# The carried attention state stored as two 64x64 blocks per pair of heads, without its zero blocks

## The chip, the cores and the metric

The kernel runs on one core of one Trainium2 chip (trn2). The metric is the device time of one execution in microseconds (us); the time before is the median of three runs. One further execution was recorded by the hardware profiler, and all rows below come from it. The engines are TensorE (PE, with its weight loads shown apart as PEld), VectorE (DVE), ScalarE (ACT), GpSimd (POOL) and SyncE (SP), which issues most of the DMAs.

## The reference, cut to what matters

Two layers run over 16 sequences of 512 tokens of width 128. Layer 0 is a selective state-space mixer followed by a sign-weight feed-forward; layer 1 is a gated linear attention with 16 heads of width 64 followed by a mixture of 8 experts. The change touches only the recurrence of the attention:

```python
def step(s, inp):                      # s: [batch, head, 64, 64]
    qi, ki, vi, gi = inp
    s = jnp.exp(gi)[:, :, None, None] * s + ki[..., :, None] * vi[..., None, :]
    o = jnp.einsum('bhk,bhkv->bhv', qi, s)
    return (s, o)
```

## The kernel before, in words

Everything is float32 except masks. A sequence has 512 tokens in four chunks of 128 (`TILES`). The attention works on pairs of heads: a head is 64 wide, so that a pair fills the 128 partitions, the even head in partitions 0 to 63 and the odd one in 64 to 127. Eight pairs make two groups of four (`f` = 0, 1). Within a chunk the attention is computed as a masked score matrix; between chunks the state carries what came before.

The kernel is one software pipeline over rounds (`rounds`): in each round one sequence `n` enters the front (input turn, convolution, parameters), the sequence before it, `i`, runs the state-space scans and the feed-forward, and the one before that, `j`, the attention; the experts' bookkeeping of `j - 1` goes on beside it. A round is written out as eight units that project queries, keys and gates (`project(u, j)`), and then eight stages `h` = 0 to 7 with `c, f = divmod(h, 2)`: chunk `c`, group `f`. Each engine runs its own list in a fixed order; semaphores join them.

On PE a stage `h` is: `update(h)` (keys by values into bank `U{f}_{c}`, for c < 3), then `front(h + 1)` (values, gates in even chunks, turned keys, masks `D`, `scores`), then work of the other two sequences, in stages 2, 4 and 6 `project_out`, and last `outputs(h)`. `outputs` fills the PSUM bank `o_banks[:, f]`. Before the change it has, for c > 0, four matmuls of `state` (128x128 per pair) by the decayed queries `qd` (L874), and then eight of `v` by the masked scores `S` (L879), one per head, whose outputs lie in partitions 0 to 63 or 64 to 127. `scores` (L828, L829) has eight matmuls that contract over 64 partitions, the even heads over rows 0 to 63 into one bank and the odd ones over rows 64 to 127 into another.

PSUM is a ring of six banks handed out in the fixed order of `ring_uses`. A PE block waits until the use before it in its bank is drained (`fill`). In a stage with an odd next chunk the order is U, v, kT, D, D, S, S, so that the second score bank of `front(h + 1)` is the bank of `U{f}_{c}` again: `scores` waits until DVE has taken that update (`add_update`, L1589 and L1591). In a stage with gates in front of it the second mask bank (L814) is that bank instead.

The state is kept per pair as a 128x128 block: the even head's 64x64 block upper left, the odd head's lower right, zeros in the two others. The zeros are written once at the start by a memset. DVE's `add_update` takes the update in two instructions, one per half of the partitions; the first raises `state_first_half`, the second frees the bank. For c = 0 these are copies (L1591), for c = 1 and 2 adds (L1589); in a round there are two stages of the first kind and four of the second. ACT's `carry_state` multiplies the state of four pairs by the chunk's decay, one 128x128 instruction for each pair (L1196), in the rounds' stages with c = 1 and 2. POOL multiplies the queries by their decay (L1944).

On DVE a stage is: `gate_out(h - 1)` (L1547, L1551), `add_update(h)`, the first half of a scan (L1432), `decay_keys` (L1573), the second half, `mask_scores(h + 1)` (L1540), products (L1440, L1425), and then normalizations and the other sequences' small work. After the last round a second part, the experts, runs from about 1980 us on; nothing of it is changed.

Of the kernel before, what the change touches and what calls it, by code (L numbers as in the profile page):

```python
# [7 lines left out]
P = 128  # L8
# [6 lines left out]
DH = 64  # L15
PAIRS = HEADS // 2
# [14 lines left out]
ALU = mybir.AluOpType  # L31
# [32 lines left out]
def at(it, per_round, k):  # L64

    return it * per_round + k
# [116 lines left out]
def ring_uses():  # L183

    uses = [("attention", "x2T"), ("attention", "wd")]
    for u in range(PAIRS):
        uses += [("attention", f"{x}{u}") for x in "qg"]
        uses += [("attention", {6: "cpT", 7: "cpd"}[u])] if u >= 6 else []
        uses += [("late", use) for use in LATE.get(u, ())]
    uses += [("attention", use) for use in front_uses(0)]  # L190
    for h in range(2 * TILES):
        c, f = divmod(h, 2)
        uses += [("attention", f"U{f}_{c}")] if c < TILES - 1 else []
        uses += [("attention", use) for use in (front_uses(h + 1) if h + 1 < 2 * TILES else ())]
        uses += [("state", use) for use, stage in STATE_OUT.items() if stage == h]
        uses += [("front", use) for use, stage in FRONT.items() if stage == h]
        uses += [("attention", f"wo_{c - 1}")] if c and f == 0 else []
    return uses
# [29 lines left out]
def build(nc, a, out):  # L228
# [6 lines left out]
    with ExitStack() as ctx:  # L235
# [3 lines left out]
        def sb(name, shape, dt=F32):  # L239
            return attention.enter_context(nc.sbuf_tensor(name, shape, dt))  # L240
# [39 lines left out]
        def sem(name):  # L280
            return ctx.enter_context(nc.semaphore(name))
# [67 lines left out]
        qd = sb("qd", [P, PAIRS, P])  # L349
# [7 lines left out]
        w_tap = S[:, 1, 2 * P:4 * P].rearrange("p (c n) -> p c n", c=HALVES)  # L357
        w_less = S[:, 2, 0:P]
        x3T = S[:, 0, :]
        state = sb("state", [P, 2, PAIRS, 2 * DH])  # L360
        oT = sb("oT", [P, PAIRS, P])
        sq = sb("sq", [P, 2, T])
        sq_less = sb("sq_less", [P, 2, 2 * P])
# [51 lines left out]
        ring_banks, o_banks = banks[:, 0:6, :], banks[:, 6:8, :]  # L415
# [8 lines left out]
        s_prep = sem("weights_prepared")  # L424
        s_alog = sem("a_log_exp")
        s_sign = sem("sign_steps")
        ring = Uses(ring_banks, [sem(f"filled{b}") for b in range(6)], [sem(f"drained{b}") for b in range(6)],
                    ring_uses(), B)
# [37 lines left out]
        s_osq = sem("o_squared")  # L466
        s_og = sem("o_gated")
        s_sq_less = sem("squares_halved")
        s_half_state = sem("state_first_half")
        s_decst = sem("state_decayed")  # L470
        s_kept = sem("chunk_fall_kept")
        s_residual = sem("attention_added")
# [55 lines left out]
            (next_row[:, 0, :], a["region"]), (token_no[:], a["token_no"]),  # L528
        ]
        WEIGHTS = 16 * len(loads)  # L530
        PREPARED = 12 + PAIRS
        ALL_TOKENS = B * T
        x_dram = a["x"].rearrange("b (c p) d -> b p c d", p=P)
        out_dram = out.rearrange("b (c p) d -> b p c d", p=P)
# [16 lines left out]
        STAGES = 2 * TILES  # L551
# [154 lines left out]
        def _(pe):  # L706
            pe.wait_ge(s_weights, WEIGHTS)

            for t in range(TAPS):
# [3 lines left out]
                for c in range(HALVES):  # L713
                    mm = pe.matmul(ring_banks[:, 0, 0:2 * P], w_tap[:, c, :], pw[:, c, :],
                                   start=(c == 0), stop=(c == 1))
                mm.then_inc(s_wmul, 1)
            pe.wait_ge(s_wconv, TAPS)
            pe.wait_ge(s_prep, PREPARED)

# [143 lines left out]
            def outputs(h, j):  # L863

                c, f = divmod(h, 2)
                drained(pe, ring, j, f"S{2 * f}_{c}", f"S{2 * f + 1}_{c}", f"v{f}_{c}")
                after(pe, s_osq, at(j, STAGES, h - 1))
                after(pe, s_og, at(j, STAGES, h - 1))
                if c:
                    pe.wait_ge(s_qd, at(j, STAGES - 2, h - 1))  # L870
                    pe.wait_ge(s_half_state, at(j, STAGES - 2, h - 1))
                    drained(pe, ring, j, f"U{f}_{c - 1}")
                for h4 in range(4 if c else 0):
                    pe.matmul(o_banks[:, f, h4 * P:(h4 + 1) * P], state[:, c % 2, 4 * f + h4, :], qd[:, 4 * f + h4, :],  # L874
                              start=(h4 == 0), stop=False)
                for h4 in range(4):
                    for odd in range(2):
                        head = 2 * (4 * f + h4) + odd
                        mm = pe.matmul(o_banks[odd * DH:(odd + 1) * DH, f, h4 * P:(h4 + 1) * P],  # L879
                                       v[:, head * DH:(head + 1) * DH], S[:, 2 * f + odd, h4 * P:(h4 + 1) * P],  # L880
                                       start=(c == 0), stop=(c == 0 or h4 == 3))
                mm.then_inc(s_O, 1)

            def update(h, j):
# [157 lines left out]
        def _(act):  # L1042
# [144 lines left out]
            def carry_state(h, j):  # L1187

                c, f = divmod(h, 2)
                if c in (0, TILES - 1):  # L1190
                    return
                act.wait_ge(s_kept, at(j, STAGES - 2, h - 1))
                act.wait_ge(s_half_state, at(j, STAGES - 2, h - 1))
                drained(act, ring, j, f"U{f}_{c - 1}")
                for t in range(4 * f, 4 * f + 4):
                    ins = nc.scalar.activation(state[:, (c + 1) % 2, t, :], state[:, c % 2, t, :], ACT.Copy,  # L1196
                                               scale=chunk_fall[:, t:t + 1])
                ins.then_inc(s_decst, 1)
# [154 lines left out]
        def _(dve):  # L1353
            nc.vector.memset(xT[:, 0:TAPS - 1], 0.0).then_inc(s_prep, 1)
            nc.vector.memset(ones[:], 1.0).then_inc(s_prep, 1)
            nc.vector.memset(state[:], 0.0).then_inc(s_prep, 1)
            dve.wait_ge(s_weights, WEIGHTS)
            for t in range(TAPS):
                if t >= 1:
# [20 lines left out]
            nc.vector.tensor_scalar(a_neg[:], a_neg[:], -1.0, None, ALU.mult).then_inc(s_prep, 1)  # L1380
            dve.wait_ge(s_prep, PREPARED)

            def full(ring, use, it):
                dve.wait_ge(ring.full_sem(use), ring.full_at(use, it))
                return ring.bank(use)

            def deviation(x, step, it):

                for t in range(TILES):
                    nc.vector.bn_stats(stats[:, t, :], x[:, t, :]).then_inc(step, 1)  # L1390

                dve.wait_ge(step, at(it, LN_STEPS, 4))
                nc.vector.tensor_tensor(mean[:], stats[:, :, 1], stats[:, :, 4], ALU.add).then_inc(step, 1)
                nc.vector.tensor_tensor(apart[:], stats[:, :, 1], stats[:, :, 4], ALU.subtract).then_inc(step, 1)
                nc.vector.tensor_tensor(var[:], stats[:, :, 2], stats[:, :, 5], ALU.add).then_inc(step, 1)
                dve.wait_ge(step, at(it, LN_STEPS, 6))
                nc.vector.tensor_tensor(apart[:], apart[:], apart[:], ALU.mult).then_inc(step, 1)
                nc.vector.tensor_scalar(mean[:], mean[:], 0.5, None, ALU.mult).then_inc(step, 1)
                dve.wait_ge(step, at(it, LN_STEPS, 8))
                nc.vector.scalar_tensor_tensor(var[:], apart[:], P / 4, var[:], ALU.mult, ALU.add).then_inc(step, 1)  # L1400
                dve.wait_ge(step, at(it, LN_STEPS, 10))
                nc.vector.tensor_scalar(var[:], var[:], 1 / P, LN_EPS, ALU.mult, ALU.add).then_inc(step, 1)  # L1402

            def normalize(x, scale, done, it):


                dve.wait_ge(scale, at(it, 1, 1))
                for t in range(TILES):
                    nc.vector.tensor_scalar(x[:, t, :], x[:, t, :], mean[:, t:t + 1], rstd[:, t:t + 1],
                                            ALU.subtract, ALU.mult).then_inc(done, 1)  # L1410

            def layer_norm(x, step, scale, done, it):
                deviation(x, step, it)
                normalize(x, scale, done, it)

            def state_part(n, part, i):

# [160 lines left out]
            def add_update(h, j):  # L1578

                c, f = divmod(h, 2)  # L1580
                if c == TILES - 1:
                    return
                new = full(ring, f"U{f}_{c}", j)[:, 0:4 * DH].rearrange("p (h d) -> p h d", d=DH)
                if c:
                    dve.wait_ge(s_decst, at(j, STAGES - 4, h - 1))
                for n, (rows, at_head) in enumerate(diagonal):
                    to = state[rows, (c + 1) % 2, 4 * f:4 * f + 4, at_head]
                    if c:
                        ins = nc.vector.tensor_tensor(to, to, new[rows], ALU.add)  # L1589
                    else:  # L1590
                        ins = nc.vector.tensor_copy(to, new[rows])  # L1591
                    ins.then_inc(ring.free_sem(f"U{f}_{c}") if n else s_half_state, 1)

            def stage(h, i, j, n):
                m = STATE_IN_STAGE.get(h) if i is not None else None
# [34 lines left out]
                if n is not None:  # L1630
                    if h == SIZES_STAGE:
                        step_sizes(n)
                    for half in range(HALVES):
                        if h == FRONT[f"z{half}"]:
                            gate_input(half, n)

            diagonal = [(slice(n * DH, (n + 1) * DH), slice(n * DH, (n + 1) * DH)) for n in range(2)]

            def closing(u, j, it):
                if u == 0:  # L1640
# [84 lines left out]
            done = next_row[:, TILES, :]  # L1725
# [112 lines left out]
        def _(pool):  # L1838
# [3 lines left out]
            nc.gpsimd.memset(rms_eps[:], HID * RMS_EPS).then_inc(s_prep, 1)  # L1842
            pool.wait_ge(s_prep, PREPARED)

# [244 lines left out]
```

## Time and profile before

| | |
|---|---|
| median of 3 runs | 2474.0 us (2472.06 to 2475.73) |
| profiled execution, its own time | 2474.75 us |
| its span | 2472.9 us |
| PE busy | 2107.4 us, 85% |
| DVE busy | 1962.8 us, 79% |
| ACT busy | 1427.6 us, 58% |
| POOL busy | 808.0 us, 33% |
| one steady round (1057.0 to 1173.5 us) | 116.5 us |

In the lists of rows, a duration is one instruction's, or of several merged ones from the first start to the last end. A float32 matmul leaves two records, so that eight matmuls show as x16. Matmuls overlap in the pipeline: how long a block of them holds PE is read from the start of the block to the start of the next, not from the durations. What stands in brackets is the engine's idle time just before the instruction and what ended it. `128*64` between the operands means that 128 partitions are contracted and the stationary operand has 64 columns.

### The profile page before, as it was taken

To read this page: it belongs to the slowest core of one execution; us is meant where nothing else is said; L and a number is where in the kernel's file an instruction comes from. 1 tells how busy PE (TensorE), PEld (TensorE's weight loads), DVE (VectorE), ACT (ScalarE), POOL (GpSimd) and SP (SyncE) were. 2 spreads that over 40 slices of the span, in tenths; PEclk is the share of its full clock that TensorE was granted. 3 is DMA by queue.
4 is the path that set the end of the run, shared out by engine and by line. 5 is a ranking of instruction groups with operands and counts; after the bars stand their busy time and mean duration, and the time that the engine had idled before them with its cause. 6 is when DMAs were issued, how large, how long until landed. Compare 5 with 4: busy or idle time off the path is not lost. (4 is left out here: it accounts for less than half of the span.)

```text
span 2472.9 us, 52605 instructions
## 1 busy us (share of the span) xinstructions
PE 2107.4 (85%) x15800; PEld 1560.8 (63%) x15929; DVE 1962.8 (79%) x3681; ACT 1427.6 (58%) x3256; POOL 808.0 (33%) x1060
## 2 busy tenths in 40 slices
PE   4389898989989898989898989899889849999980
PEld 1147565656657565657575656566566749999980
DVE  2787989798988888888988897989885447777768
ACT  2366766666667675666767666666655413333334
POOL 0111424141415141423324241414141333333337
PEclk9699999999999999999999999999989969999995
DMA  3452424152433324243424241524230042122117
GB/s 118 103 126 61 107 69 117 50 124 61 111 86 81 102 64 102 65 114 78 108 69 101 68 116 51 124 60 111 72 92 14 30 151 59 55 60 59 55 52 196
DMA packets 160526, 212.88 MB, mean 86 GB/s; under 512 B 20296, under 2 KB 97104, under 8 KB 160064
## 3 DMA queue, kind: packets, MB, share of 16 engines
q1 hardware_dynamic: 138192, 144.20, 19.7%
q0 software_dynamic: 22272, 67.92, 13.4%
q8 instruction: 31, 0.51, 0.1%
q14 instruction: 31, 0.25, 0.0%
HBM read 134.71 MB, written 28.08 MB: 66 GB/s over the span
## 5 line engine op out<-in xcount | busy, mean ns | idle before, releaser
L1432 DVE TENSOR_TENSOR_SCAN hs<-decay,push 128x512 f32<-128x512 f32 x256 | 320.1, 1272 | 7.1
L1184 ACT ACTIVATE S<-banks,fall_tok 128x128 f32<-128x128 f32 x1024 | 278.8, 385 | 27.7 <-PE banks L816 27.4
L1003 PE MATMUL banks<-rowsT,w_here 128*128 128x128 f32 x2176 | 269.6, 278 | 6.5 <-DVE w_here L1774 6.5
L1003 PEld LDWEIGHTS banks<-rowsT,w_here 128*128 128x128 f32 x2176 | 256.0, 193 | 10.1 <-issue 9.1
L1853 POOL DMA_DIRECT2D y<-ch x96 | 88.1, 918 | 477.2 <-DVE ch L1440 374.5
L1944 POOL TENSOR_TENSOR qd<-q,q_fall 128x512 f32<-128x512 f32 x96 | 159.4, 1660 | 208.7 <-ACT chunk_fall L1169 208.7
L1540 DVE TENSOR_TENSOR S<-banks,S 128x512 f32<-128x512 f32 x256 | 167.8, 683 | 64.2 <-PE banks L828 44.9
L1985 POOL DMA_INDIRECT results_scratch<-rows_out,result_to x136 | 132.2, 972 | 241.2 <-ACT rows_out L1310 234.5
L1425 DVE TENSOR_TENSOR push<-du,b_all 128x1024 f32<-128x1024 f32 x128 | 198.1, 1547 | 2.0 <-DMA b_all<-bc_scratch 2.0
L1299 ACT ACTIVATE tanh_h<-banks 128x512 f32<-128x512 f32 x136 | 81.3, 598 | 203.3 <-PE banks L1003 203.3
L1547 DVE SCALAR_TENSOR_TENSOR oT<-tog,banks 128x512 f32<-128x512 f32 x128 | 87.2, 681 | 136.0 <-ACT sq L1152 135.9
L828 PE MATMUL banks<-q,k 64*128 64x128 f32 x1024 | 149.2, 287 | 46.0 <-DVE state L1589 25.3
L1922 POOL DMA_INDIRECT rows_scratch<-x,row_now x128 | 174.1, 1360 | 40.0 <-issue 32.6
L1095 ACT ACTIVATE decay<-delta,a_neg 128x512 f32<-128x512 f32 x256 | 171.8, 729 | 17.5 <-DVE hs L1432 17.1
L797 PE MATMUL banks<-x2T,w_k 128*128 128x512 f32 x256 | 134.0, 605 | 45.5 <-DVE k L1533 45.5
L828 PEld LDWEIGHTS banks<-q,k 64*128 64x128 f32 x1024 | 125.0, 189 | 61.1 <-issue 29.5
L1440 DVE TENSOR_TENSOR ch<-hs,c_all 128x1024 f32<-128x1024 f32 x128 | 159.9, 1249 | 4.0 <-DMA y<-ch 1.8
L1858 POOL TENSOR_TENSOR rstd<-var,minus_half 128x4 f32<-128x4 f32 x48 | 48.7, 1015 | 333.0 <-DVE var L1402 333.0
L844 PE MATMUL banks<-w_v,x2T 128*128 128x512 f32 x256 | 152.5, 679 | 0.0
L829 PE MATMUL banks<-q,k 64*128 64x128 f32 x1024 | 149.7, 287 | 0.0
L901 PEld LDWEIGHTS banks<-w_o,oT 128*128 128x128 f32 x1024 | 125.5, 196 | 36.0 <-issue 27.5
L1014 PE MATMUL banks<-w,act_h 128*128 x1088 | 143.7, 275 | 0.7 <-DVE act_h L1766 0.4
(221 smaller groups left out, 5096.5 us busy)
## 6 DMA issues: line engine op xcount, KB each, us to landing
y<-ch POOLq DMA_DIRECT2D x96, 512.0 KB, 5.5
b_all<-bc_scratch SPq DMA_DIRECT2D x128, 256.0 KB, 3.9
c_all<-bc_scratch SPq DMA_DIRECT2D x128, 256.0 KB, 3.6
q_fall<-fall_scratch SPq DMA_DIRECT2D x192, 128.0 KB, 3.3
rows_in<-rows_scratch SPq DMA_DIRECT2D x136, 66.0 KB
both<-results_scratch SPq DMA_DIRECT2D x32, 256.0 KB, 3.4
w<-w_dram SPq DMA_DIRECT2D x3, 2048.0 KB, 9.6
x_tok<-x_dram SPq DMA_DIRECT2D x16, 256.0 KB, 3.2
```

The source lines that it names most:

```text
L828: even = pe.matmul(low[:, at_h], k[0:DH, pair, here], q[0:DH, pair, here], start=True, stop=True)
L829: odd = pe.matmul(high[:, at_h], k[DH:P, pair, here], q[DH:P, pair, here], start=True, stop=True)
L844: pe.matmul(bank, x2T[:, here], w_v[:, f * T:(f + 1) * T], start=True, stop=True).then_inc(full, 1)
L1003: mm = pe.matmul(bank_h[:, u % 2, n, here], w_here[:, u % 2, n, here], x, start=True, stop=True)
L1095: nc.scalar.activation(decay[:, n % 2, h, :], delta[:, h, :], ACT.Exp, scale=a_neg[:, h, n:n + 1]).then_inc(s_decay, 1)
L1184: ins = nc.scalar.activation(S[:, g, here], bank[:, here], ACT.Exp, bias=fall_tok[:, head:head + 1])
L1425: nc.vector.tensor_tensor(push[:], du[:], b_all[:, slot, :].unsqueeze(1).broadcast_to([P, HALVES, T]), ALU.mult).then_inc(s_push, 1)
L1432: nc.vector.tensor_tensor_scan(hs[:, h, :], decay[:, n % 2, h, :], push[:, h, :], 0.0, ALU.mult, ALU.add).then_inc(s_scan, 1)
L1440: nc.vector.tensor_tensor(ch[:, n % 2, :, :], hs[:], c_all[:, slot, :].unsqueeze(1).broadcast_to([P, HALVES, T]), ALU.mult).then_inc(s_ch, 1)
L1540: nc.vector.tensor_tensor(S[:, g, :], full(ring, f"S{g}_{c}", j), S[:, g, :], ALU.mult).then_inc(ring.free_sem(f"S{g}_{c}"), 1)
L1922: nc.gpsimd.indirect_dma_start(out=rows_dram, out_offset=bass.IndirectOffsetOnAxis(ap=row_now[:, n, t:t + 1], axis=0), in_=x3_rows[:, t, : ...
L1944: nc.gpsimd.tensor_tensor(qd[:, pairs, :], q[:, pairs, c * P:(c + 1) * P], q_fall[:, f, :].rearrange("p (t n) -> p t n", n=P), ALU.mult).t ...
```

## The change

The state becomes [128, 2, 8 pairs, 64]: per pair a 128x64 strip, the even head's 64x64 block in partitions 0 to 63 and the odd head's in 64 to 127, one below the other, with no zeros. Three things follow. PE multiplies each head's block by itself, eight matmuls of 64 rows by 64 columns where four of 128 by 128 were, and they now come behind the `v` by `S` matmuls of the same bank. DVE takes an update in one instruction over all 128 partitions, and the semaphore `state_first_half` with PE's and ACT's waits for it is gone. ACT's decay instructions have 64 columns for 128. The memset at the start is gone, and an unused function with it.

```diff
-        state = sb("state", [P, 2, PAIRS, 2 * DH])
+        state = sb("state", [P, 2, PAIRS, DH])
...
-        PREPARED = 12 + PAIRS
+        PREPARED = 11 + PAIRS
...
                 if c:
                     pe.wait_ge(s_qd, at(j, STAGES - 2, h - 1))
-                    pe.wait_ge(s_half_state, at(j, STAGES - 2, h - 1))
                     drained(pe, ring, j, f"U{f}_{c - 1}")
-                for h4 in range(4 if c else 0):
-                    pe.matmul(o_banks[:, f, h4 * P:(h4 + 1) * P], state[:, c % 2, 4 * f + h4, :], qd[:, 4 * f + h4, :],
-                              start=(h4 == 0), stop=False)
                 for h4 in range(4):
                     for odd in range(2):
                         head = 2 * (4 * f + h4) + odd
                         mm = pe.matmul(o_banks[odd * DH:(odd + 1) * DH, f, h4 * P:(h4 + 1) * P],
                                        v[:, head * DH:(head + 1) * DH], S[:, 2 * f + odd, h4 * P:(h4 + 1) * P],
-                                       start=(c == 0), stop=(c == 0 or h4 == 3))
+                                       start=(c == 0 or h4 == 0), stop=(c == 0))
+                for h4 in range(4 if c else 0):
+                    for odd in range(2):
+                        rows = slice(odd * DH, (odd + 1) * DH)
+                        mm = pe.matmul(o_banks[rows, f, h4 * P:(h4 + 1) * P], state[rows, c % 2, 4 * f + h4, :],
+                                       qd[rows, 4 * f + h4, :], start=False, stop=(h4 == 3))
                 mm.then_inc(s_O, 1)
...
                 act.wait_ge(s_kept, at(j, STAGES - 2, h - 1))
-                act.wait_ge(s_half_state, at(j, STAGES - 2, h - 1))
                 drained(act, ring, j, f"U{f}_{c - 1}")
...
-            nc.vector.memset(state[:], 0.0).then_inc(s_prep, 1)
...
                 new = full(ring, f"U{f}_{c}", j)[:, 0:4 * DH].rearrange("p (h d) -> p h d", d=DH)
+                to = state[:, (c + 1) % 2, 4 * f:4 * f + 4, :]
                 if c:
                     dve.wait_ge(s_decst, at(j, STAGES - 4, h - 1))
-                for n, (rows, at_head) in enumerate(diagonal):
-                    to = state[rows, (c + 1) % 2, 4 * f:4 * f + 4, at_head]
-                    if c:
-                        ins = nc.vector.tensor_tensor(to, to, new[rows], ALU.add)
-                    else:
-                        ins = nc.vector.tensor_copy(to, new[rows])
-                    ins.then_inc(ring.free_sem(f"U{f}_{c}") if n else s_half_state, 1)
+                    nc.vector.tensor_tensor(to, to, new, ALU.add).then_inc(ring.free_sem(f"U{f}_{c}"), 1)
+                else:
+                    nc.vector.tensor_copy(to, new).then_inc(ring.free_sem(f"U{f}_{c}"), 1)
```

PE's list before, from the end of stage 2 into stage 3 (`banks<-w_o,oT` and `banks<-ones,sq_less` are `project_out`, `banks<-v,kd` is `update(3)`, `banks<-w_v,x2T` the values of `front(4)`):

```order
L901 MATMUL banks<-w_o,oT 128x128 x8
L903 MATMUL banks<-ones,sq_less 128x1 x4
L874 MATMUL banks<-qd,state 128x128 x4
L879 MATMUL banks<-S,v 64x128 x8
L891 MATMUL banks<-v,kd 64x64 x8
L844 MATMUL banks<-w_v,x2T 128x512
```

The same place of the changed kernel:

```order
L901 MATMUL banks<-w_o,oT 128x128 x8
L903 MATMUL banks<-ones,sq_less 128x1 x4
L874 MATMUL banks<-S,v 64x128 x8
L880 MATMUL banks<-qd,state 64x128 x8
L891 MATMUL banks<-v,kd 64x64 x8
L843 MATMUL banks<-w_v,x2T 128x512
```

The state's matmuls are twice as many and stand behind the `v` by `S` block, directly ahead of the next update.

DVE's list before, at the start of stage 1 of a steady round (`x<-place` ends the experts' row numbers, `oT` and `sq_less` are `gate_out(0)`, `hs` is a scan, `kd` the decayed keys):

```order
L1656 COPY x<-place 128x4
L1545 ISA
L1547 SCALAR_TENSOR_TENSOR oT<-tog,banks 128x512
L1551 TENSOR_TENSOR sq_less<-sq 128x256
L1591 COPY state<-banks 64x4x64 x2
L1430 REGISTER_ALU
L1431 REGISTER_ALU
L1432 SCALAR_TENSOR_TENSOR hs<-decay,push 128x512
```

The same place of the changed kernel:

```order
L1645 COPY x<-place 128x4
L1539 ISA
L1541 SCALAR_TENSOR_TENSOR oT<-tog,banks 128x512
L1545 TENSOR_TENSOR sq_less<-sq 128x256
L1583 COPY state<-banks 128x256
L1424 REGISTER_ALU
L1425 REGISTER_ALU
L1426 SCALAR_TENSOR_TENSOR hs<-decay,push 128x512
```

The order of DVE's work is the same; the two half-height copies have become one of full height.

## Rows read from the trace of the kernel before

**Rows 1.** The page: span, and the busy time of each engine.

```profile
span 2472.9 us, 52605 instructions
PE 2107.4 (85%) x15800; PEld 1560.8 (63%) x15929; DVE 1962.8 (79%) x3681; ACT 1427.6 (58%) x3256; POOL 808.0 (33%) x1060
```

**Rows 2.** Windows, one steady round: busy us of each engine, granted clock, DMA.

```profile
core 0: us, PE busy (x) PEld busy (x) DVE busy (x) ACT busy (x) POOL busy (x), PEclk, DMA share, GB/s
1057.00:1173.50 116.50, 105.39 (x774) 72.41 (x782) 99.80 (x179) 78.06 (x181) 38.52 (x50) 0.99 0.35 89
```

**Rows 3.** Waits, whole span: us in total, times, longest.

```profile
ACT sq L1152 <- PE banks L879: 108.7, 69, 1.8
PE banks L828 <- DVE state L1589: 25.3, 16, 4.6
PE banks L828 <- DVE state L1591: 20.8, 15, 2.0
DVE S L1362 <- DMA token_no<-token_no_dram: 18.4, 1, 18.4
```

**Rows 4.** PE in order of time, stages 0 and 1 of this round.

```profile
1106.63 0.39 PE L816 MATMUL banks<-fall_parts,nsel 112*128 112x128 bf16 x4
1108.31 0.34 PE L828 MATMUL banks<-q,k 64*128 64x128 f32 x1 [1.29 <-DVE state L1591]
...
1116.59 0.39 PE L816 MATMUL banks<-fall_parts,nsel 112*128 112x128 bf16 x4
1118.46 0.37 PE L828 MATMUL banks<-q,k 64*128 64x128 f32 x1 [1.49 <-DVE state L1589]
```

**Rows 5.** DVE in order of time, stages 0 to 3 of this round.

```profile
1098.23 0.86 DVE L1591 COPY state<-banks 64x256 f32<-64x256 f32 x2
...
1100.70 0.69 DVE L1573 TENSOR_TENSOR kd<-banks,to_end 128x512 f32<-128x512 f32 x1 [0.35 <-PE banks L836]
...
1107.31 0.86 DVE L1591 COPY state<-banks 64x256 f32<-64x256 f32 x2
...
1117.55 0.86 DVE L1589 TENSOR_TENSOR state<-state,banks 64x256 f32<-64x256 f32 x2
...
1128.53 0.69 DVE L1547 SCALAR_TENSOR_TENSOR oT<-tog,banks 128x512 f32<-128x512 f32 x1 [0.99 <-ACT sq L1152]
```

**Rows 6.** Groups by line, whole span: busy us, mean ns, idle before.

```profile
L1589 DVE TENSOR_TENSOR state<-state,banks 64x256 f32<-64x256 f32 x128 | 53.0, 414 | 2.0
L1573 DVE TENSOR_TENSOR kd<-banks,to_end 128x512 f32<-128x512 f32 x96 | 66.3, 691 | 25.1 <-PE banks L836 23.1
L1196 ACT ACTIVATE state<-state,chunk_fall 128x128 f32<-128x128 f32 x256 | 84.2, 444 | 0.0
```

**Rows 7.** Who waited for the adds L1589, whole span: us, times.

```profile
  PE banks L814: 4.2, 5
```

**Rows 8.** PE's waits, 1756 to 1970 us: us, times, longest.

```profile
PE banks L814 <- DVE state L1589: 3.0, 1, 3.0
```

**Rows 9.** PE in order of time, `outputs(2)` and what follows it.

```profile
1125.69 1.14 PE L874 MATMUL banks<-qd,state 128*128 128x128 f32 x8
1126.76 1.09 PE L879 MATMUL banks<-S,v 128*64 128x128 f32 x16
1127.68 0.64 PE L891 MATMUL banks<-v,kd 128*64 128x64 f32 x16
```

**Rows 10.** PE in order of time, the end of the scores of stage 2.

```profile
1133.13 0.27 PE L829 MATMUL banks<-q,k 64*128 64x128 f32 x1
1133.23 0.27 PE L828 MATMUL banks<-q,k 64*128 64x128 f32 x1
1133.24 0.27 PE L829 MATMUL banks<-q,k 64*128 64x128 f32 x1
1133.44 0.62 PE L748 MATMUL banks<-xc,w_x 128*40 128x512 f32 x1
```

**Rows 11.** PE in order of time, the opening of the next round.

```profile
1172.77 0.65 PE L730 MATMUL banks<-eye,x_new 128*128 128x128 f32 x4 [1.01 <-DVE x_new L1409]
```

More of the change, by code:

```diff
@@ L468, in build @@
         s_sq_less = sem("squares_halved")
-        s_half_state = sem("state_first_half")
         s_decst = sem("state_decayed")
@@ L1410, in normalize @@
                                             ALU.subtract, ALU.mult).then_inc(done, 1)
-            def layer_norm(x, step, scale, done, it):
-                deviation(x, step, it)
-                normalize(x, scale, done, it)
             def state_part(n, part, i):
@@ L1635, in stage @@
                             gate_input(half, n)
-            diagonal = [(slice(n * DH, (n + 1) * DH), slice(n * DH, (n + 1) * DH)) for n in range(2)]
             def closing(u, j, it):
```

## The prediction

> **What bounds the kernel now.** I read the page first. PE is busy 85% of the span and DVE 79%, ACT 58% [rows 1]; these are averages, and the changed instructions stand only in the 16 rounds that hold an attention sequence. So the next view is the windows: one steady round takes 116.5 us, with PE busy 105.4, DVE 99.8 and ACT 78.1, at a granted clock of 0.99 [rows 2]. [...] PE idles 11 us of a round, so I ask what ends its waits. In the list of waits two entries name the instructions that the change touches: PE's scores (L828) waited 25.3 us for the state adds L1589 and 20.8 us for the state copies L1591, 31 times in all [rows 3]. PE's timeline shows where: twice in a steady round, 1.29 us in stage 0 and 1.49 us in stage 1 [rows 4]. Both times `scores` wants the bank of the last update, and DVE has not taken it.
>
> Is DVE late there by its own work, or because it waited for PE? In its timeline, from the copies at 1098.23 to the gate at 1128.53, the only idle time over 0.2 us is 0.35 us before `kd` at 1100.70, for PE's turned keys, and then 0.99 us at 1128.53, for ACT's squares, which follow PE [rows 5]. So from 1100.70 to 1128.5 DVE is the pacing engine and PE waits for it; behind 1118.5 PE paces and DVE waits. Every microsecond off DVE in the first stretch is worth one, in the second nothing; for PE it is the other way round.
>
> **The change part by part.** *DVE.* An update took two instructions, 0.86 us from the first's start to the second's end [rows 5], 414 ns each [rows 6]. What one instruction over 128 partitions and 256 elements takes, no row shows for this line. The nearest rows bound it: 414 ns for half the partitions and the same 256 elements per partition, and 691 ns for 128 partitions with 512 elements, also out of PSUM [rows 6]. Since it has the element count of the first, I take 0.42 us, and 0.69 as the far end. It saves 0.86 - 0.42 = 0.44 us per update, 96 times (six per sequence), 42 us of DVE time. What of it arrives:
> - stage 0, copy at 1098.23: nothing. DVE comes 0.44 us earlier to 1100.70 and there waits 0.79 us for PE in place of 0.35.
> - stage 1, copy at 1107.31: its bank ends PE's first wait. 1.29 becomes 0.85; PE gains 0.44.
> - stage 2, add at 1117.55: it is now 0.88 us earlier (this one's 0.44 and that of the copy before), PE arrives 0.44 earlier, so that the second wait goes from 1.49 to 1.05; PE has gained 0.88 in all. For this DVE must not meet a new wait in between. Its inputs there come from PE, which is 0.44 earlier too, from ACT, which had them ready, and from POOL and DMAs queued long before.
> - stages 3 to 5: DVE waits for ACT and PE, so its savings become idle time, except where an add ends a wait of L814: 4.2 us in the whole span [rows 7], 3.0 of it in one place of the last loaded round [rows 8].
>
> Over the kernel: 13 steady rounds and the first, 14 x 0.88 = 12.3 us. In the round from 1756 us on PE waits three times for state instructions, 4.6 us [rows 3] and 3.0 us [rows 8] among them: four steps of 0.44, 1.8. In the last round, where DVE carries no other sequence, 0.4. Of the other 1.2 us at L814, 1.0. Sum 15.5 us. With the far end of 0.69 us per update the saving per update falls to 0.17 and the sum to 6.
>
> *PE.* This is the part that can spoil it, since `outputs(2)` to `outputs(7)` stand where PE paces. Before, the state block held PE from 1125.69 to 1126.76, 1.07 us, and the `v` by `S` block to 1127.68, 0.92 us: 1.99 together [rows 9]. The state block becomes eight matmuls of 64 rows by 64 columns. How do small matmuls run beside each other? Two rows bound it. The `v` by `S` block has 16 records that differ in column halves and takes 0.92 us, so two run at once [rows 9]. The scores differ in row halves: L828 and L829 start 0.01 us apart, and pairs follow each other every 0.11 us [rows 10], so two run at once there too. The new pairs differ in both, upper left and lower right of the array. No row shows that. I take it that they run in pairs, 8 steps x 0.11 = 0.88 us, which is what the four full-size matmuls stream in too: the zero blocks cost PE no time. The far end is one after the other, 16 x 0.11 = 1.76 us.
>
> Then there is the change from one shape of block to another. From the last score pair to the next block of another shape pass 0.20 us (1133.24 to 1133.44) where a step is 0.11 [rows 10]: 0.09 us for the change, and some 0.04 for the first small weight load that nothing covers, as in 0.92 against 8 x 0.11 [rows 9]. After the change both blocks end on such a change: 2 x (0.88 + 0.09 + 0.04) = 2.02 us against 1.99. Around it, the entry from full-size blocks in stages 2 and 4 is one change more than before, and in the others `v` by `S` in front spares one. I book 0.03 us x 96 = 3 us. Ends: 0.1 us better each, if the 64-column loads hide wholly (-10 us), and 0.2 us worse each, if this new shape drains longer (+19 us).
>
> The waits of `outputs` stay ahead of its first matmul. The one removed, for the first half of the state, was for an instruction two stages back: `outputs(2)` starts its state block at 1125.69 [rows 9], and the copy for its group, that of stage 0, was done at 1099.1 [rows 5]. Behind the moved block stands only ACT's square, which waits for the end of `outputs` as before.
>
> *ACT.* 256 instructions of 444 ns [rows 6] lose half their columns. That saves between nothing and half of 256 x 444 ns, 57 us, of ACT's time. It lies beside ACT's waits for PE, 108.7 us at L1152 alone [rows 3], and the DVE adds that need the result come a stage later and are not held by it: L1589 has 2.0 us of idle time before its 128 instructions [rows 6]. I book 0. *The memset* lies under DVE's wait of 18.4 us for the weights at the start [rows 3]: 0.
>
> Sum: 2474.75 - 15.5 + 3 = 2462.3 us for the profiled execution. That execution is 0.75 us over the median of the runs, so that I say 2462 us.
>
> **Rivals.** *A. The 64x64 pairs run one after another.* Two row halves of the array would then not write one PSUM bank at once, though the outputs lie in different partitions. For it: the scores, the only row halves in the trace, go to two banks [rows 10]. Against: the column halves of `v` by `S` do write one bank at once [rows 9], and the new pairs differ in columns too. Price: 0.88 us x 96 = 84 us on PE where it paces; of the last block of a round some 0.4 us hide under the 1.01 us wait at the opening [rows 11], 7 us. 2462 + 77 = 2539 us. It decides as soon as a block takes 0.16 us more than now, since 96 x 0.16 is the gain of 15.5 us. [...]
>
> *B. The change of tiling eats the gain.* At 0.16 us more per block than now (15.5 us over 96 blocks) nothing is left, 2475 us, with 2469 to 2482 around it. For it: in each stage there is a shape that the kernel has nowhere now, and 0.09 us is measured for one kind of change only. Against: the small load is short, and the row gives a drain of one step at most.
>
> *C. More of DVE's time arrives.* If the copy of stage 0 and the later adds count as well, up to 42 us would go, 2435 us; half of that beyond the forecast, 2448. Against: DVE's idle time at 1100.70 and 1128.53 [rows 5]. The projections of the next round wait for DVE too, but DVE starts them only after the last `outputs`.
>
> **How the numbers follow.** About 0.2%, 5 us, is what a measurement of this kernel can tell from no change. The forecast has 62%, and its own range is 2454 to 2470; at its upper end the DVE instruction is slow or the tiling change dear, so that 5 of the 62 lie within 5 us of no change. B has 18%: 10 within 5 us, 5 above, 3 still faster. A has 12%, C 8%. Faster is 57 + 3 + 8 = 68%, within 0.2% is 5 + 10 = 15%, slower 5 + 12 = 17%. The range reaches down to C's half, 2448, less 2 for the spread of the runs, and up to the forecast with both far ends, 2462 + 10 for DVE and 16 more for PE's +19 in place of +3, 2488, of which I take 2484, since both together are unlikely. A stays outside.
>
> **What would show it.** In the trace after: one state add of about 0.42 us; PE's two waits in a steady round at 0.85 and 1.05 us, and a round of 115.7 us; from the start of `v` by `S` to the start of the next update 2.0 us, with even and odd state matmuls starting 0.01 us apart. If these start 0.11 us apart or more and the block takes 1.8 us, A holds. If the waits fall as said and the round does not, B. If DVE's gate no longer waits at stage 3, C. I am wrong, too, if the one add takes 0.7 us.

## The result and the profile after

The changed kernel takes 2519.03 us (median, 2517.77 to 2524.02), the kernel before 2473.03 in its four (2467.97 to 2475.73): ratio 1.0197, interval 1.0177 to 1.0217. By the medians it is 46 us slower, where 12 us faster was forecast.

I start where the prediction's own steps can be checked. PE's timeline of one stage 2, the same place as [rows 9] (start, duration, line):

```profile
1155.20 1.09 PE L874 MATMUL banks<-S,v 128*64 128x128 f32 x16
1156.22 1.09 PE L880 MATMUL banks<-qd,state 64*64 64x128 f32 x16
1157.25 0.69 PE L891 MATMUL banks<-v,kd 128*64 128x64 f32 x16
```

The sixteen records of the small state matmuls hold PE from 1156.22 to 1157.25, 1.03 us, and their records start in pairs, 0.01 us apart and 0.11 us from pair to pair, as in the prediction's sign for the forecast; `v` by `S` takes 1.02. Together 2.05 us against 1.99 before and 2.02 forecast. The groups by line (busy, mean ns, idle before) answer to [rows 6]:

```profile
L1195 ACT ACTIVATE state<-state,chunk_fall 128x64 f32<-128x64 f32 x256 | 70.6, 392 | 0.0
L1581 DVE TENSOR_TENSOR state<-state,banks 128x256 f32<-128x256 f32 x64 | 26.1, 408 | 0.0
L1583 DVE COPY state<-banks 128x256 f32<-128x256 f32 x32 | 13.2, 414 | 0.0
```

One DVE instruction over all partitions takes as long as one over half of them. The list of waits (total, times, longest) answers to [rows 3], with one entry that is new:

```profile
ACT sq L1152 <- PE banks L880: 105.0, 68, 1.8
PE banks L729 <- issue: 61.0, 12, 5.9
PE banks L827 <- DVE state L1581: 14.4, 15, 3.9
PE banks L827 <- DVE state L1583: 14.0, 15, 1.6
```

The two waits for the state fell from 25.3 and 20.8 us to 14.4 and 14.0. So the parts of the sum that these lines show came about nearly as booked, and the kernel is slower all the same. The new entry is PE's first instruction of a round, the turn of the input at L729: 12 times, 5.1 us each, and "issue" means that the profile shows nothing that released it. Before, PE waited there 1.01 us for DVE [rows 11]. PE's timeline of one opening:

```profile
1206.65 1.11 PE L729 MATMUL banks<-eye,x_new 128*128 128x128 f32 x4 [5.45 <-issue]
1208.44 2.04 PE L787 MATMUL banks<-x2T,w_d 128*112 128x512 f32 x2 [0.68 <-ACT x2T L1102]
1210.28 1.91 PE L796 MATMUL banks<-x2T,w_q 128*128 128x512 f32 x2
...
1213.97 0.27 PE L901 MATMUL banks<-w_o,oT 128*128 128x128 f32 x1
```

And the windows of 2 us around it (busy us of PE, PEld, DVE, ACT, POOL; granted clock; DMA):

```profile
1203.80:1205.80 2.00, 0.00 (x0) 0.00 (x0) 0.41 (x1) 0.00 (x0) 0.00 (x0) 0.97 0.15 52
1205.80:1207.80 2.00, 1.11 (x4) 0.71 (x4) 0.00 (x0) 0.00 (x0) 0.00 (x0) 0.50 0.30 97
1207.80:1209.80 2.00, 1.36 (x2) 0.78 (x3) 0.76 (x1) 1.81 (x3) 0.00 (x0) 0.50 0.00 0
1209.80:1211.80 2.00, 2.00 (x3) 0.67 (x2) 1.90 (x3) 1.16 (x2) 0.00 (x0) 0.50 0.00 0
1211.80:1213.80 2.00, 2.00 (x5) 0.90 (x4) 2.00 (x3) 1.76 (x4) 0.00 (x0) 0.82 0.00 0
1213.80:1215.80 2.00, 2.00 (x19) 1.83 (x17) 1.97 (x4) 0.11 (x1) 0.00 (x0) 1.00 0.84 198
```

For 2 us no engine does anything but one DVE instruction; then PE, having stood for 5.45 us, is granted a clock of 0.50, the lower of the two values that the trace's clock records have (1.00 and 0.50), for 6 us and more, so that the first projections take 2.04 and 1.91 us.

The views leave out branches, but the trace has a record of each. TensorE's 12 branches back to the head of its loop last 0.21 us each before, and 4.6 to 6.6 us after, 5.8 in the mean. In the opening above the branch runs from 1200.23 to 1206.39 us, and the first transpose starts at 1206.65. So PE stands in the branch itself.

What does the branch wait for, if for no engine? In the page's list of DMA queues, the queue of the instructions themselves gives the hint. Before (packets, MB, share of the DMA engines):

```profile
q8 instruction: 31, 0.51, 0.1%
```

After:

```profile
span 2518.1 us, 54032 instructions
PE 2122.4 (84%) x16568; PEld 1559.2 (62%) x16697; DVE 1912.4 (76%) x3584; ACT 1412.6 (56%) x3256; POOL 788.0 (31%) x1060
q8 instruction: 141, 2.31, 0.4%
```

110 fetches more, 16.4 KB each (1.80 MB / 110). I counted TensorE's instructions in the two built programs, a float32 matmul as four (it leaves two records on PE and two on PEld), any other matmul or turn (transpose) as two: 8067 before and 8439 after. Up to 343 us the kernel before has 13 fetches, 254.5 instructions apart in the mean, which I take for blocks of 256 (their places are compared at the end of the experiments). That is 31.5 and 33.0 blocks. So the kernel before fetched every block once, its loop of 13 rounds too, and the changed one fetched about nine more at each of the loop's 12 turns (108). The loop has 1689 instructions before, 6.6 blocks, and 1785 after, 6.97: in each of the six `outputs` with c > 0, four more matmuls of four instructions. The traces have the same count of the loop: from one branch back to the next they hold 782 weight loads before and 830 after, and 125 records of other kinds; with a matmul to each weight load that is 1689 and 1785.

This is **theory F**: if TensorE's loop reaches over more blocks than stay loaded, every turn fetches it again, PE stands at its first instruction, and the clock falls behind the stand. Since a loop can begin anywhere in a block, it must depend on the place of its head too. The rivals: the loss comes from the state's new layout or from the new shape of matmul (**S**), in which case moving the code does nothing; and later, that the loss grows with the shift (**G**). By length alone both loops fit into seven blocks, but the one of 6.6 stayed loaded (31 fetches, 0.21 us per branch) and the one of 6.97 did not (141 fetches, 5.8 us).

### The profile page after: what moved, and what is told of

Same layout as the page of the kernel before. It is cut to its first block, busy times and chain, and to the rows that moved or that the text cites. A ratio compares the mean times of both kernels' runs of the same rounds, so it can differ in the third digit from the quotient of the medians.

```text
span 2518.1 us, 54032 instructions
## 1 busy us (share of the span) xinstructions
PE 2122.4 (84%) x16568; PEld 1559.2 (62%) x16697; DVE 1912.4 (76%) x3584; ACT 1412.6 (56%) x3256; POOL 788.0 (31%) x1060
## 4 chain that ended last, share of the span: by engine, by line
PE 53%; DVE 20%; issue 10%; ACT 9%; DMA 4%; POOL 1%; DVEq 1%; SPq 1%; ACTq 0%; POOLq 0%
PE banks L1003 8%; PE banks L901 5%; PE banks L848 4%; PE banks L1014 4%; PE banks L843 3%; PE banks L796 3%; DVE hs L1426 3%; DVE ch L1434 3%; PE banks L827 3%; PE banks L874 3%; PE banks L880 3%; PE banks L739 3%; ACT S L1184 2%; DVE push L1419 2%; PE banks L903 2%
## 5 line engine op out<-in xcount | busy, mean ns | idle before, releaser
L827 PE MATMUL banks<-q,k 64*128 64x128 f32 x1024 | 148.3, 285 | 28.4 <-DVE state L1581 14.4
L1911 POOL DMA_INDIRECT rows_scratch<-x,row_now x128 | 156.5, 1223 | 39.9 <-issue 36.1
L827 PEld LDWEIGHTS banks<-q,k 64*128 64x128 f32 x1024 | 124.2, 188 | 43.3 <-issue 20.8
L874 PE MATMUL banks<-S,v 128*64 128x128 f32 x2048 | 145.3, 279 | 0.0
```

The costliest lines, as they stand in the source:

```text
L827: even = pe.matmul(low[:, at_h], k[0:DH, pair, here], q[0:DH, pair, here], start=True, stop=True)
```

## The experiments

In those that move the loop, PE's loop head is set to a place (0 to 255) in its block of 256; nothing else changes but a branch ahead of the loop:

```diff
-            with eng.Fori(3, B) as r:
+            pe_loop = dict(head_slot={mybir.EngineType.PE: 96}) if eng.engine == mybir.EngineType.PE else {}
+            with nc.Fori(3, B, engines=bass.OrderedEngineSet([eng.engine]), **pe_loop) as r:
```

**The kernel before, head at 96.** It ends at 96 + 1689 = 1785.

> The kernel before, with nothing changed but where TensorE's round loop lies among its instructions: its first instruction is put at place 96 of a block of 256. From the traces: the kernel before fetched 31 blocks of instructions on queue q8, the changed one 141, 110 more of 16.4 KB, and TensorE then stood 5.1 us per loop turn, 12 times, before the opening transpose for no reason of data. Counted in the built programs, TensorE's loop is 1689 instructions before and 1785 after. Theory F (fetch by blocks): the loop stays loaded as long as it lies in seven blocks of 256 (1792 places), and is fetched anew in every turn when it needs an eighth. 96 + 1689 = 1785 places: seven blocks, so 2470 to 2478 us, about 31 fetches on q8, no wait of the opening transpose for issue. Rival S (the 64x64 shape costs the time: the transposes behind it wait for the array): also 2474 us here. This run is the control for the next.

Measured 2470.45 us against 2470.33, ratio 0.9998 (0.9984 to 1.0013). The page has 31 fetches and the branches back last 0.21 us; setting the place costs nothing.

```profile
q8 instruction: 31, 0.51, 0.1%
```

**The kernel before, head at 128.** The same edit with 128; it ends at 1817, beyond seven blocks (1792).

> The same, with the loop's first instruction at place 128 of a block: 128 + 1689 = 1817 places, eight blocks. Theory F: with not one instruction of the loop changed, q8 shows some 140 fetches, the opening transpose waits some 5 to 6 us in each of 12 loop turns, and the time is 2474 + 12 x 5 = 2534 us (2515 to 2545). Rival S, in which the 64x64 matmuls cost the time: 2474 us and 31 fetches, since no such matmul is in it.

Measured 2544.61 us, ratio 1.0300 (1.0273 to 1.0327). From the page:

```profile
span 2539.2 us, 52734 instructions
q8 instruction: 139, 2.28, 0.4%
```

The waits:

```profile
PE banks L731 <- issue: 68.0, 12, 6.6
```

This kernel has none of the change in it and shows a loss of the same kind and size: 108 more fetches, 12 waits of 5.7 us, branches back of 5.4 to 7.3 us, and a span 69 us over that with the head at 96 (76 us separate the changed kernel from the one with its head at 0, below). S falls here.

**The changed kernel, head at 0.** The same edit in the changed kernel with 0; it ends at 1785.

> The changed kernel with TensorE's loop put at place 0 of a block: 0 + 1785 places, seven blocks (1792) by seven places. Theory F: some 33 fetches, no wait for issue at the opening, and 2519 - 61 = 2458 us, about 15 us faster than the kernel before (2450 to 2466). Rival S: 2519 us, as the changed kernel is. If my count of the loop is short by over seven instructions, the fetches stay at some 140 and the time at 2519 with theory F too; the fetch count tells these apart.

Measured 2444.39 us (2441.44 to 2444.89), ratio 0.9887 (0.9861 to 0.9913) to the kernel before: 26 us faster by the medians, 28 by the ratio. The fetches are as theory F has them, but the time lies below its 2450 to 2466 us; what gave the rest is asked in the two runs of parts. From its page:

```profile
span 2442.0 us, 54161 instructions
q8 instruction: 33, 0.54, 0.1%
```

Its list of waits:

```profile
PE banks L828 <- DVE state L1582: 14.4, 15, 3.9
PE banks L828 <- DVE state L1584: 13.9, 15, 1.6
PE banks L730 <- DVE x_new L1408: 18.5, 16, 2.4
```

The waits for the state are those of the changed kernel, the wait for "issue" is gone, PE waits for DVE again, and the branches back last 0.21 us. One opening in PE's timeline:

```profile
1159.75 0.65 PE L730 MATMUL banks<-eye,x_new 128*128 128x128 f32 x4 [1.08 <-DVE x_new L1408]
1161.07 1.11 PE L788 MATMUL banks<-x2T,w_d 128*112 128x512 f32 x2 [0.68 <-ACT x2T L1103]
...
1164.60 1.95 PE L902 MATMUL banks<-w_o,oT 128*128 128x128 f32 x16
```

And the window of 2 us in which it begins, at full clock:

```profile
1159.70:1161.70 2.00, 1.28 (x6) 0.79 (x7) 1.98 (x3) 1.27 (x3) 0.00 (x0) 1.00 0.35 132
```

From the turn to the first `w_o` pass 4.85 us, in the changed kernel 7.32 (1206.65 to 1213.97): 2.5 us for the clock. With the stand that makes 12 x (5.1 - 1.2) = 47 us and 12 x 2.5 = 30, 77 us; the two spans differ by 76.1.

**The changed kernel, branch announced.** The place of the loop is left alone. The option adds one instruction to TensorE's loop, which then has 1786; the trace has it as `BRANCH_PREFETCH_HINT`, 13 times. The edit:

```diff
-            with eng.Fori(3, B) as r:
+            pe_loop = dict(hint_back_edge=True) if eng.engine == mybir.EngineType.PE else {}
+            with nc.Fori(3, B, engines=bass.OrderedEngineSet([eng.engine]), **pe_loop) as r:
```

> [...] Rival S: 2519 us. [...]

Measured 2445.71 us, ratio 0.9897 (0.9872 to 0.9922), branches back of 0.23 us, and again

```profile
q8 instruction: 33, 0.54, 0.1%
```

My estimate had been 2460 to 2475 us: the changed kernel's 2519 us less most of the 5.1 us of each turn, with its fetches (about 140) going on and the loop's first block among them early enough. No run shows this: the wait is gone, but the fetches stop (33), and the time lies below the estimate, where the kernel with its head at 0 lies too. So nothing is wrong with eight blocks as such. My reading, which no trace shows as a whole: without the announcement the block behind the loop's last is fetched ahead, and where the loop has eight, that ninth puts out the first.

The times of the fetches, from the view of the DMAs by windows, bear out a part of it. In the changed kernel, in the loop's first turn, from 340 us to the branch back at 353.4 us, where TensorE goes into the loop's eighth block:

```profile
q8 instruction: 1, 0.02, 0.5%
```

From 353.4 to 362 us, with the branch and the opening behind it:

```profile
q8 instruction: 2, 0.03, 1.6%
```

And from 362 to 473 us, in the rest of the next turn:

```profile
q8 instruction: 7, 0.11, 0.4%
```

With the branch announced the same view has no line for q8 from 340 to 1730 us (the fetches on either side come at 335.1 and 1735.5 us), so that the eighth block is there without a fetch when TensorE comes to it. Nor has it one from 341 to 1730 us in the run below with its head at 9, which announces nothing and uses two places of its eighth block (340.4 and 1737.8 us). In both runs the eighth block was thus fetched at least one block ahead, and from that I take the fetch at the eighth block of the changed kernel to be for a block behind the loop. That this one takes the place of the first is argued from the two fetches behind the branch; no trace tells what a fetch puts out.

**PE's part alone**, head at 0: the eight small state matmuls behind `v` by `S`, on the state as it was, with DVE's two instructions and ACT's 128 columns. The lines that it adds (the four 128x128 matmuls are gone):

```diff
...
+                for h4 in range(4 if c else 0):
+                    for odd in range(2):
+                        rows = slice(odd * DH, (odd + 1) * DH)
+                        mm = pe.matmul(o_banks[rows, f, h4 * P:(h4 + 1) * P], state[rows, c % 2, 4 * f + h4, rows],
+                                       qd[rows, 4 * f + h4, :], start=False, stop=(h4 == 3))
```

> Part of the change alone: the state keeps its 128x128 blocks with zeros, DVE and ACT are as before, and TensorE multiplies only the two 64x64 blocks of each pair, behind the v by S block as in the change. TensorE's loop is put at place 0, so that it stays in seven blocks. Read from the changed kernel's trace, its blocks from the v by S block to the next other work take 0.17 us more in stages 2 and 4, 0.07 us less in stages 3 and 5, and the same in 6 and 7: 0.2 us per round, 3 us in all. Theory P (what I booked): 2470 + 3 = 2473 us (2469 to 2477). Rival Q (the 64x64 blocks save TensorE time by themselves, which would explain why the changed kernel with its loop in place gained 26 us and not 12.5): 2458 to 2464 us.

Measured 2465.16 us against 2474.45, ratio 0.9972 (0.9955 to 0.9989). That is neither theory's range: P had 2469 to 2477, Q 2458 to 2464. A round at full clock, once of the kernel before and once of this one, shows the small matmuls at +0.1 us (columns as in [rows 2]):

```profile
590.56:705.60 115.04, 103.89 (x774) 71.60 (x782) 99.75 (x178) 77.79 (x181) 39.12 (x50) 1.00 0.36 89
```

```profile
1412.90:1528.04 115.14, 104.42 (x830) 71.21 (x830) 99.65 (x178) 77.73 (x180) 39.78 (x50) 1.00 0.36 89
```

So the blocks themselves save nothing, and Q falls by the round and not by the time. The 9 us between the medians I put down to the clock, which is argued: in the profiled executions five of 13 steady rounds ran at 1.00 here and one in the kernel before, but these two spans are only 3.8 us apart, and why the rounds run so is not shown. The waits for the state are as before within 1.6 us (23.7 and 20.8).

**DVE's part alone**, head at 0: one instruction for both halves, PE's four 128x128 matmuls left; the waits for `state_first_half` are gone here too. The odd heads' blocks are written to the even heads' columns, so that what the state carries for them is left out of the output; sizes and order are those of the real work. Its main lines:

```diff
...
-                for n, (rows, at_head) in enumerate(diagonal):
+                to = state[:, (c + 1) % 2, 4 * f:4 * f + 4, 0:DH]
```

> The other part alone: DVE takes an update in one instruction of 128 partitions, TensorE multiplies full 128x128 blocks as before, ACT decays them as before; TensorE's loop at place 0. The odd heads' blocks are written into the wrong columns, so the carried part of the output isn't the reference's; every size and wait is the changed kernel's. [...] Steady rounds at a granted clock of 1.00 take 113.7 us (115.04 before). Rival Q, that the gain is TensorE's shape: 2462 to 2470 us.

Here P was my estimate of 2455 us, from 15.5 us of shorter waits, 3 us of shape and the rest from fewer stretches at a granted clock of 0.50, down to 2442 if these fall out as in the changed kernel with its head at 0. Measured 2441.82 us, ratio 0.9868 (0.9844 to 0.9892), at the lower end of that and far below Q's 2462 to 2470. A round at full clock takes 113.55 us, 1.49 less than before:

```profile
818.74:932.29 113.55, 104.15 (x782) 71.62 (x782) 96.84 (x172) 77.70 (x180) 37.59 (x50) 1.00 0.36 90
```

With both parts it takes 113.85 (the kernel with its head at 0):

```profile
1046.59:1160.44 113.85, 104.31 (x830) 71.20 (x830) 96.85 (x172) 76.81 (x181) 37.53 (x50) 1.00 0.37 91
```

Other rounds at 1.00 agree with these within 0.05 us in either kernel, but for the first of the loop. So the gain is DVE's, and with PE's and ACT's parts a round takes 0.3 us more; I put that down to PE, whose shape costs time that DVE no longer covers, since ACT's part was not tried alone.

**The changed kernel, head at 15.** It ends at 1800.

> The changed kernel with TensorE's loop at place 15 in place of 0: 15 + 1785 = 1800 places, eight past the seven blocks (1792). Only the place differs from the run at place 0. Theory F (fetch by blocks): some 140 fetches on q8, a wait for issue of 5 to 6 us at each of 12 loop turns, 2515 to 2525 us. If the stay of the loop depended on its length and not on where its ends fall, it would be 2444 us and 33 fetches, as at place 0.

Measured 2532.84 us, ratio 1.0241 (1.0215 to 1.0267), 88 us above the same kernel at 0, which ran on another chip; against the kernel before, run beside each, it is 58 us slower and the one at 0 26 us faster, so 84 us. The mechanism is as expected, with branches back of 5.4 to 8.0 us, and the loss is larger: F's range ended at 2525 us. From the page:

```profile
span 2529.8 us, 54161 instructions
q8 instruction: 141, 2.31, 0.4%
```

The waits:

```profile
PE banks L730 <- issue: 69.3, 12, 7.3
```

**Heads at 6 and at 9**, one run each, to see whether the loss is a step and where.

> The changed kernel, TensorE's loop head at place 6 of its block of 256, so that the loop's 1785 instructions end at 1791 of the 1792 places of seven blocks. Theory F (a loop in seven blocks stays loaded, one that reaches into an eighth is fetched again at every turn) expects what place 0 gave: about 33 instruction fetches, no wait at the opening for which the profile names no releaser, span 2440 to 2446 us. Rival G (the loss grows with the shift, 15 places having cost 88 us) expects some 35 us more, about 2477 us, and 60 to 80 fetches.

> The same with the head at place 9: the end is at 1794, two places into the eighth block. Theory F expects the full loss: about 141 fetches, 12 waits at the opening of 5 to 7 us each, span 2515 to 2535 us. Rival G expects about 2495 us and 80 to 110 fetches.

At 6, 2441.2 us against 2474.34; at 9, 2445.75. The spans and fetches, first at 6:

```profile
span 2439.0 us, 54161 instructions
q8 instruction: 33, 0.54, 0.1%
```

and at 9:

```profile
span 2443.5 us, 54161 instructions
q8 instruction: 33, 0.54, 0.1%
```

G falls: nothing is lost up to 9 and everything at 15. F holds in its kind, but its expectation for 9, the full loss, failed: the edge lies a few places off, by my count between 1794 and 1800, not at 1792. I did not narrow it down.

That it is the place, together with the length, that decides, is shown by the kernel before at 96 and 128 and by the changed one at 0 to 9 and 15. By the count of the built programs the changed kernel's loop begins 1878 instructions into the program, 86 places into a block, and would reach into an eighth, as it behaves. The loop before begins at 1786, 250 places in, and would reach into one too, and does not. The count of instructions is right, but not where the blocks begin, which the times of the fetches tell. Counted in the trace (a weight load and its matmul as two), the first six fetches on q8 come at instructions 180, 495, 712, 977, 1182 and 1448 in the kernel before, and at 176, 493, 712, 1020, 1210 and 1459 in the changed one. That fits blocks that begin at 158, 414, 670 and so on, every 256, each fetch coming 0 to 94 instructions later; with a set head the fetches in the loop come from 8 before to 98 after the beginnings that the set place gives. On this count the loop before begins at 1760, some 66 places into a block (to about ten), and ends at 1755: seven blocks. The changed one begins at 1852, some 158 places in, and ends at 1943: eight. So theory F holds for these two as well.

## Why the prediction was wrong

**The step that failed** is "PE" in the change part by part. It weighed how long the new matmuls stream and drain, and booked 3 us. It left out that there are 96 more instructions in each turn of the loop, though the diff and [rows 9] gave their number, and where the loop comes to lie with 92 more ahead of it: it then reaches into an eighth block, and each branch back lasts 5.8 us for 0.21. That term, put at nothing, is 76 us, and no rival had it: rival A came out near the time (2539) by a mechanism that is not there, as the state block of 1.03 us shows. Signs were on the page of before: 31 fetches are the whole program once, which holds only as long as the loop stays loaded, and the 774 + 782 records of a round [rows 2] are already 6.1 blocks before control instructions are counted.

**DVE's one instruction**: right, 0.41 us where 0.42 was taken. **PE's two waits**: forecast 0.85 and 1.05 us, measured 0.8 and 0.8 (the waits of the round of 1089 to 1207). The 0.27 us more at the second came from DVE: behind one instruction in place of two, `kd` started 1.14 us after the first half scan's start where it had been 1.25, and was 0.66 for 0.69 us long. Seen from the `x2T` copy of a full-clock round, PE's scores come 0.45 us earlier in stage 0 and 1.15 in stage 1, where 0.44 and 0.88 were forecast.

**PE's changes of shape**: right in kind and size. Booked 3 us; a round costs 0.1 us more alone and 0.3 with DVE's part, 1 to 4 us over 14 rounds. Rival B is refuted. Rival A is not borne out: the 16 records run in pairs and take 1.03 us, where one after the other would have been 1.76. Rival C came about in part: DVE's part alone gains 1.49 us of a round at full clock, where 0.88 was booked, though C's own sign did not come; DVE's gate of stage 3 still waits, 1.27 us at 1157.99 in the changed kernel.

**ACT at nothing**: 392 ns for 444, 14 us less work, and its waits for PE went only from 108.7 to 105.0 us. Nothing in the traces contradicts it; it was not tried alone.

**The clock**: nothing was booked for it, which was wrong. A round at 0.99 takes 1.4 us more than one at 1.00 (116.45 and 115.04 us); in the round of [rows 2] the clock is at 0.65 and 0.50 from 1089 to 1093 us and full elsewhere. With the head at 0, four of 13 steady rounds are at 1.00, before one was. Per steady round the gain is 1.94 us (116.93 to 114.99 in the mean), 1.19 of it at full clock (0.88 - 0.2 had been forecast) and 0.75 from fewer such stretches: 15.5 and 9.8 us over 13 rounds. The last loaded round went from 114.64 to 109.45, but it took 110.7 in the kernel before with its head at 96, so that only 1.3 of this is the change's (1.8 forecast). The sum without the fetches was thus too careful, 2444 for 2462. Why a round has fewer such stretches is not shown.

## What to carry to other kernels

Count the instructions of TensorE's loop before adding to it, a float32 matmul as four, and set the count against the blocks of 256 that the fetches showed: here a change that removes work lost 76 us, 3%, because its loop reached into one block more. In the page, compare the packets of the instruction queue before and after, and look for a wait "<- issue" at a loop's first instruction; if it is there, set the place of the loop's head or announce the branch back (`hint_back_edge`). Here that turns a change that costs 46 us into one that gains 25 to 28. Where the loop's head lies is read from the times of the fetches rather than from a count of the program.

## What the runs showed of the hardware

- TensorE's instructions came in blocks of 256, 16.4 KB. A loop of 12 turns back that reached over seven blocks cost no fetches beyond the first (31 and 33 in all), one that reached into an eighth by 8 places or more cost nine per turn (139 to 141), by 2 places none, and with the branch announced eight cost none (33).
- The branch back lasted 0.21 to 0.23 us where the loop's turns brought no fetches and 4.6 to 8.0 us where they did. PE stood 5.1 to 5.8 us in the mean, and in the opening shown TensorE was granted 0.50 for some 6 us from the end of the stand on, another 2.5 us. In spans a turn cost 5.7, 6.3 and 7.3 us in the three kernels that had the loss.
- Sixteen records of 64x64 matmuls, the even ones from and to partitions 0 to 63 and the odd ones from and to 64 to 127, in one bank, took 1.03 us, as long as eight records of 128x128 (1.07 us) [rows 9].
- DVE took 408 ns over 128 partitions and 256 elements and 414 ns over 64 [rows 6]: partitions were free. ACT took 392 ns for 64 columns and 444 for 128: halving them saved 12%.
